# A decoder layer on eight cores: a new front of the kernel, first maxima in another bank, a ternary column sum in one pass, and new instruction orders

## The chip, the cores and the metric

The kernel runs on one Trainium2 chip, on all 8 of its cores. Each core works on its own eighth of the batch, eight sequences, and the cores exchange nothing. The time is the device time in microseconds (us) of the slowest core. The kernel before takes 207.5 us, the median of three runs (207.37 to 207.72).

## The reference

For each of 64 sequences of 256 tokens by 256 features the reference computes three blocks, each with a residual and a layer norm without weights behind it:

- causal self-attention with 16 heads of 16 features: `q = x @ Wq.T + bq`, `k`, `v` likewise, softmax of `q k / 4` under a causal mask, times `v`, then `@ Wp.T + bp`;
- attention of a single head over a context of 77 rows, with keys and values the same: `softmax(h ctx^T - 1e9 * above_diagonal) ctx`;
- a matrix of ternary weights: `scale = max(mean(|W|), 1e-5)`, `w = clip(round(W / scale), -1, 1)`, and `h @ (w * scale).T`.

All of it is in fp32 with small tolerances. The kernel therefore splits operands into a high part (fp32r, a rounded fp32) and a low part, the rest, and adds three passes: high by high, low by high, and high by low.

## The kernel before, in words

Every engine executes a list of steps written out by hand (`ORDER`): a word is a step, `*4` repeats it. The steps wait for one another through semaphores, and an engine never overtakes its own list. What counts is therefore the place of a step in its engine's list as much as its cost.

For one sequence the steps on TensorE are: `qk` twice (12 fp32r matmuls each: queries and keys of one half of the heads, written to bank `ps_head`), `v` (12 matmuls, same bank), eight steps `s`, `mT` twice (transposes of the row maxima, bank `ps_head`), `av` four times, then the tail steps `proj`, `h1T`, `score`, `pT`, `xav`, `h2T`, `ffn`, which use one of two banks `ps_tail`, by the parity of the sequence.

A step `s` does two things side by side. It writes the scores of head pair m to `ps_max` (VectorE then reads the row maxima from there, `maxr`), and it writes the transposed scores of pair m-5, less their maxima, to `ps_st` (ScalarE takes the exponential from there, `exp`; GpSimd then puts zeros above the diagonal, `sel`). Step `s` m waits until `maxr` m-1 is done, since `ps_max` has room for one pair. There are 64 pairs on a core and so 69 steps `s`; they are the beat of the kernel, and everything else on TensorE stands between two of them.

The maxima of four pairs go through `least` (VectorE), `negmax` (GpSimd), `mT` (TensorE) and `nmT` (ScalarE) before the first `s` that subtracts them.

From the second sequence on, queries and keys are split into parts (`hi` on ScalarE, `lo` on GpSimd), and SyncE moves them by eight DMAs (`stk`) into the stacked tiles from which `s` reads (`q_stack`, `k_stack`, `k_cross`). SyncE issues in its list's order, loads and stores included.

At the front TensorE executes matmuls on a tile of zeros: `ramp` (13 of 512 columns, `WARM_START`), and `warmA` (one each, bank `ps_av`) where it would wait. The first `xT`, the transposed input, is split on ScalarE and VectorE; the weights come in five DMAs of 256 KB, the first two holding queries and keys together for one half of the heads, and are split in the same way (`w_hi`, `w_lo`). The masks are built by GpSimd and copied to three other groups of partitions by three small DMAs (`copy_masks`), for which SyncE waits in its list.

For the last sequence the tail works on halves, and two quantities are prepared: the mean over features of the context, and the column sums of the ternary matrix (`wf_sum`), which let a norm be applied after a matmul. In the kernel before both sums are written to `ps_head` by step `sums`, near the end, with plain fp32 operands.

The lines: `three_passes` L823 (matmuls L827), `stay_warm` L841 (L843), `mT` L930, `s` L969, L975, L979 and L991, `av` L1036, `maxr` L678, `exp` L539, `sel` L401, `lo` L415, `stk` L344 and L346, `w_hi` L485, `w_lo` L634, `xT_hi` L494, `kq` L505 and L506, `sums` L1077 and L1080, `norm2` L570, `ynT_hi` L548.

## Time and profile before

| what | value |
|---|---|
| median of three runs | 207.5 us |
| the profiled execution, its own time | 206.15 us |
| its span, on its slowest core (core 1) | 204.4 us |
| spans of the eight cores | 202.0 to 204.4 us |
| TensorE busy | 189.2 us, 93% of the span |
| VectorE, ScalarE, GpSimd busy | 147.3, 133.3, 132.4 us |

The span runs from a core's first to its last instruction. The busy time of TensorE counts each matmul until its modelled end, so short waits between two matmuls are hidden in it. Averages over the whole span hide three stages: the front until the beat of `s` runs evenly, the long middle, and the tail after the last `s`.

### The profile page before, as it was taken

To read this page: it belongs to the slowest core of one execution; us is meant where nothing else is said; L and a number is where in the kernel's file an instruction comes from. 1 tells how busy PE (TensorE), PEld (TensorE's weight loads), DVE (VectorE), ACT (ScalarE), POOL (GpSimd) and SP (SyncE) were. 2 spreads that over 40 slices of the span, in tenths; PEclk is the share of its full clock that TensorE was granted. 3 is DMA by queue.
4 is the path that set the end of the run, shared out by engine and by line. 5 is a ranking of instruction groups with operands and counts; after the bars stand their busy time and mean duration, and the time that the engine had idled before them with its cause. 6 is when DMAs were issued, how large, how long until landed. Compare 5 with 4: busy or idle time off the path is not lost. (4 is left out here: it accounts for less than half of the span.)

```text
span 204.4 us, 6872 instructions; the slowest of 8 cores (202.0 to 204.4 us)
## 1 busy us (share of the span) xinstructions
PE 189.2 (93%) x2636; PEld 146.4 (72%) x2636; DVE 147.3 (72%) x384; ACT 133.3 (65%) x269; POOL 132.4 (65%) x236
## 2 busy tenths in 40 slices
PE   7999999999899999999999799999999999998860
PEld 2688568667777878788888588888876688776540
DVE  5453543757778478788886549968779997679994
ACT  3545534557639786697776627796967576787742
POOL 7250319937995984585949936998654979844332
PEclk9999999999999999999999969999999999999995
DMA  5830334457876365106358552155464200111004
GB/s 135 217 96 28 82 75 91 94 119 169 208 200 148 82 134 123 38 17 140 75 113 214 139 128 57 30 128 169 103 132 112 72 3 0 55 53 56 0 0 154
DMA packets 20962, 20.37 MB, mean 100 GB/s; under 512 B 2681, under 2 KB 19266, under 8 KB 20930
## 3 DMA queue, kind: packets, MB, share of 16 engines
q1 hardware_dynamic: 20930, 19.94, 40.7%
q8 instruction: 21, 0.34, 0.8%
q14 instruction: 11, 0.09, 0.2%
HBM read 6.77 MB, written 2.10 MB: 43 GB/s over the span
## 5 line engine op out<-in xcount | busy, mean ns | idle before, releaser
L678 DVE TENSOR_REDUCE rowmax<-ps_max 128x6 f32<-128x768 f32 x64 | 60.8, 950 | 35.8 <-PE ps_max L975 35.7
L539 ACT ACTIVATE probs<-ps_st 128x768 f32<-128x768 f32 x64 | 51.7, 808 | 30.9 <-PE ps_st L991 30.6
L401 POOL TENSOR_SCALAR_AFFINE_SELECT probs<-probs 128x512 f32<-128x512 f32 x64 | 39.9, 645 | 10.5 <-ACT probs L539 10.5
L969 PE MATMUL ps_max<-k_stack,q_stack 32*128 32x256 f32 x224 | 31.5, 298 | 3.7 <-DMA k_cross<-qk_parts 1.5
L979 PE MATMUL ps_st<-q_stack,k_stack 32*128 32x256 f32 x224 | 31.5, 299 | 0.0
L969 PEld LDWEIGHTS ps_max<-k_stack,q_stack 32*128 32x128 f32 x224 | 21.4, 182 | 14.1 <-DVE rowmax L678 4.9
L464 POOL TENSOR_TENSOR rstd<-vareps,neg_half 128x2 f32<-128x2 f32 (+1 forms) x27 | 17.9, 664 | 17.5 <-DVE negmean L760 14.1
L969 PE MATMUL ps_max<-k_cross,q_stack 32*128 32x256 f32 x224 | 25.7, 274 | 0.0
L1036 PE MATMUL ps_av<-probs,v_ext 128*32 128x128 f32 (+1 forms) x512 | 25.2, 330 | 0.2 <-POOL probs L401 0.2
L979 PE MATMUL ps_st<-q_stack,k_cross 32*128 32x256 f32 x224 | 25.3, 273 | 0.0
L991 PE MATMUL ps_st<-negmax_t,pick 2*128 2x256 bf16 (+3 forms) x256 | 22.1, 248 | 0.0
L415 POOL TENSOR_TENSOR qk_parts<-qk_full,qk_parts 128x512 fp32r<-128x512 f32 x14 | 17.9, 1276 | 6.3 <-ACT qk_parts L515 6.3
L969 PEld LDWEIGHTS ps_max<-k_cross,q_stack 32*128 32x128 f32 x224 | 21.6, 184 | 0.0
L979 PEld LDWEIGHTS ps_st<-q_stack,k_stack 32*128 32x128 f32 x224 | 20.8, 182 | 0.9 <-issue 0.7
L979 PEld LDWEIGHTS ps_st<-q_stack,k_cross 32*128 32x128 f32 x224 | 21.0, 184 | 0.0
L1036 PEld LDWEIGHTS ps_av<-probs,v_ext 128*32 128x32 f32 x512 | 14.0, 109 | 9.0 <-issue 2.7
L827 PE MATMUL ps_head<-xT_hi,wqk_hi 128*128 128x256 f32 x64 | 19.7, 308 | 0.4 <-DVE wqk_lo L634 0.2
L559 ACT ACTIVATE h<-h,shift,rstd 128x256 f32<-128x256 f32 x32 | 17.6, 593 | 3.0 <-POOL shift L469 2.7
L975 PE MATMUL ps_max<-mask_rows 32*128 32x256 bf16 x128 | 18.5, 279 | 0.0
L827 PE MATMUL ps_head<-xT_lo,wqk_hi 128*128 128x256 f32 x64 | 18.0, 281 | 0.0
L827 PE MATMUL ps_head<-xT_hi,wqk_lo 128*128 128x256 f32 x64 | 18.0, 281 | 0.0
L827 PEld LDWEIGHTS ps_head<-xT_hi,wqk_hi 128*128 128x128 f32 x64 | 12.0, 188 | 3.4 <-issue 3.4
(163 smaller groups left out, 513.5 us busy)
## 6 DMA issues: line engine op xcount, KB each, us to landing
q_stack<-qk_parts SPq DMA_DIRECT2D x28, 128.0 KB, 2.4
k_stack<-qk_parts SPq DMA_DIRECT2D x28, 128.0 KB, 2.4
k_cross<-qk_parts SPq DMA_DIRECT2D x56, 64.0 KB, 2.1
xT_raw<-in_xT SPq DMA_DIRECT2D x8, 256.0 KB, 3.3
xt<-in_x SPq DMA_DIRECT2D x8, 256.0 KB, 3.6
out<-o_sb SPq DMA_DIRECT2D x7, 256.0 KB, 2.2
w_raw<-in_weights SPq DMA_DIRECT2D x5, 256.0 KB, 4.5
ctx_sb<-in_ctx SPq DMA_DIRECT2D x8, 77.0 KB
```

Of the source, the lines that this page charges most:

```text
L401: pool.affine_select(out=part, in_=part, compare_op=ALU.is_ge, fill=0.0, base=0, pattern=[[0, 4], [1, P]], channel_multiplier=-1).then_inc ...
L415: pool.tensor_tensor(out=qk_parts[:, b, :, 1, :], in0=qk_full[:, b], in1=qk_parts[:, b, :, 0, :].bitcast(F32), op=ALU.subtract).then_inc(f ...
L464: pool.tensor_tensor(out=rstd[:, b, ln, ts], in0=vareps[:, b, ln, ts], in1=neg_half[:, ts], op=ALU.pow).then_inc(rstd_ok[ln], inc)
L539: act.activation(probs[:, g % 2, r].rearrange("p b h q -> p h b q"), ps_st[:, :].rearrange("p (h b q) -> p h b q", h=2, b=4)[:, :, 0:3], A ...
L559: last = act.activation(z, z, ACT.Identity, bias=shift[:, b, ln, t:t + 1], scale=rstd[:, b, ln, t:t + 1])
L678: dve.tensor_reduce(rowmax[:, g % 2, r // 2, 2 * (r % 2):2 * (r % 2) + 2, 1:4], ps_max[:, :].rearrange("p (h w) -> p h w", h=2)[:, :, 0:3 * P]
L827: last = pe.matmul(dst, a, m, start=(c == 0 and at == 0), stop=(c == EC - 1 and at == len(passes) - 1), skip_group_check=(end - first < EC))
L969: return pe.matmul(ps_max[:, 512 * h + at:512 * h + at + keys.stop - keys.start], q[:, queries], key[:, keys], start=start, stop=False, sk ...
L975: return pe.matmul(out_blocks, mask_rows[at, 0, :], mask_rows[at, 1, :].unsqueeze(1) .to_broadcast([HW, 2, P]), start=False, stop=True, sk ...
L979: return pe.matmul(ps_st[:, 512 * h + at:512 * h + at + queries.stop - queries.start], key[:, keys], q[:, queries], start=start, stop=Fals ...
L991: return pe.matmul(ps_st[:, 512 * h + at:512 * h + at + queries.stop - queries.start], pick[odd_head][rows, :], negmax_t[rows, s // 4 % 2, ...
L1036: last = pe.matmul(ps_av[HW * j:HW * j + HW, a * S:a * S + (S if kb == 0 else P)], v_ext[:, n % 2, 1 - kb, R * c + 2 * j + a, :], probs[:, ...
```

## The change

- The first pair of weight loads becomes three: queries of the first half of the heads (128 KB), keys of it (128 KB), and the second half as before (256 KB). SyncE issues the first of them ahead of the first `xT`. The second `xT` and the weights of `v` are issued behind `copy_masks` instead of ahead of it.
- The high part of the first `xT` is made by VectorE (`x0_hi`, a new step) instead of ScalarE.
- The first `qk` (`first_qk`) waits for each piece by itself: high by high for queries and then for keys, then the low part of `xT`, then the low parts of the weights.
- The first two groups of maxima (sequence 0) are transposed into `ps_tail[0]` instead of `ps_head`; so the first `mT` no longer waits for the second `v` to be copied out. The sum of absolute weights moves to `ps_tail[1]`.
- The column sums of the ternary matrix move out of `sums` to a new step `wftot`, after the 21st step `s`, with an fp32r matrix of ones: two matmuls in `ps_tail[1]`. `ctxc` on VectorE waits for `sums` directly.
- `WARM_START` goes from 13 to 8, `warmA` from 18 to 10, `warmC` from 13 to 11.
- All five orders are written anew. The first 16 gaps between steps `s` on TensorE change most: the second `qk` moves behind the first `s`, the first `v` behind the second, the second `v` from behind the fourth to behind the sixth, and `bias_row` in front of the ninth. Later on, single steps move by one to three gaps.

The core of the diff, with the tensor and sync orders:

```diff
-WARM_START = 13
+WARM_START = 8
 "tensor":
-        "ramp qk warmA*4 qk s v s qk s qk s v s mT abs_sum warmA*2 s warmA*4 s warmA*4 s warmA*4 s mT bias_row s qk s "
-        "av s av s mT av s qk s av s v s mT av s qk s av s proj mT s qk s av s av h1T s v s score mT proj s pT qk s "
+        "ramp qk warmA*4 s qk s v s qk s qk s abs_sum mT warmA*2 s v s warmA*4 s bias_row s mT qk s av s av s*2 mT av s "
+        "qk s av s v s mT av s qk s av s proj s mT wftot qk s av s av v h1T s proj mT score s qk pT s av*2 s h1T xav "
...
 "scalar":
-        "xT_hi w_hi*3 kq*2 xT_hi v_copy xT_hi kq w_hi kq hi*2 v_copy nmT xT_hi exp*4 nmT exp kq exp hi exp*2 nmT exp kq "
+        "w_hi*3 kq xT_hi w_hi kq v_copy kq hi kq nmT exp v_copy hi exp xT_hi w_hi exp xT_hi exp nmT exp kq hi exp*3 nmT "
...
 "vector":
-        "xT_lo w_lo*3 maxr abs_part maxr*3 least maxr tern_scale maxr tern_sign maxr*2 least maxr*4 least y maxr "
+        "w_lo x0_hi xT_lo w_lo*2 maxr w_lo maxr*3 abs_part least maxr tern_scale maxr*3 least bias_copy tern_sign*2 "
...
 "gpsimd":
-        "xT_lo qB*2 lo negmax*2 lo xT_lo sel*4 xT_lo sel*2 lo negmax sel div sel*3 div negmax lo sel xT_lo sel*2 "
+        "xT_lo qB*2 negmax lo*2 xT_lo negmax sel*3 xT_lo sel lo sel*3 negmax bias*2 sel div sel*2 div negmax lo sel*2 "
...
 "sync":
-        "load_xT load_w*2 load_vecs load_w load_xT copy_masks load_bp load_w*2 load_xT*2 stk*3 load_xT load_x*2 "
-        "load_ctx*3 stk load_x*2 load_xT stk load_xT stk*4 load_xT load_ctx*2 load_x*2 stk load_ctx stk*2 load_x*2 "
-        "stk*2 store load_ctx*2 store*8 ",
+        "load_w load_xT load_w*2 load_vecs copy_masks load_xT load_w load_xT load_w load_bp load_w load_ctx*3 load_xT "
+        "load_x*3 stk load_xT stk*4 load_x load_xT*2 stk*2 load_xT load_x stk load_ctx*2 stk load_x stk*2 load_x stk "
+        "load_x stk*2 load_ctx*2 store load_ctx store*8 ",
...
+        def maxima_bank(n):
+            return (ps_head if n > 0 else ps_tail[0])[:, :].bitcast(BF16)
...
+            def first_x_high(n, k):
+                dve.wait_ge(xT_in[0], D)
+                dve.tensor_copy(xT_hi[:, 0], xT_raw[:, 0]).then_inc(first_xT_hi_ok, 1)
...
+            def wf_total(n, k):
+                pe.wait_ge(tern_ok, 1)
+                pe.wait_ge(bias_ok, 1)
+                for c in range(EC):
+                    last = pe.matmul(ps_tail[1][:, E:2 * E], ones_r[:, :], wfT[:, c, :], start=(c == 0), stop=(c == EC - 1))
+                last.then_inc(mm_wf, 1)
...
+            def first_qk(n, k):
+                pe.wait_ge(first_xT_hi_ok, 1)
+                pe.wait_ge(w_hi_ok, 1)
+                passes(0, wqk_hi, xT_hi, True, False)
+                pe.wait_ge(w_hi_ok, 2)
+                passes(1, wqk_hi, xT_hi, False, False)
+                pe.wait_ge(first_xT_lo_ok, 1)
+                passes(0, wqk_hi, xT_lo, False, False)
+                passes(1, wqk_hi, xT_lo, False, False)
+                pe.wait_ge(w_lo_ok, 1)
+                passes(0, wqk_lo, xT_hi, False, True)
+                pe.wait_ge(w_lo_ok, 2)
+                passes(1, wqk_lo, xT_hi, False, True).then_inc(mm_qk, 1)
...
             def mT(n, c):
-                if g == 0:
-                    pe.wait_ge(v_ok, 2)
-                elif g == 1 or n == B - 1:
+                if g == 1 or n == B - 1:
                     pe.wait_ge(nmT_ok, g)
...
             def sums(n, k):
-                for c in range(EC):
-                    last = pe.matmul(ps_head[:, 256:256 + E], ones[:, :], wfT[:, c, :].bitcast(F32), start=(c == 0),
-                                     stop=(c == EC - 1))
```

Later in its list `norm2` on ScalarE moves too: of its first three, two stood behind `exp` 47 and 49 and one behind `exp` 61, now they stand behind `exp` 55, 57 and 61, and the fourth, which stood behind the last `exp`, is at 61 as well.

## Rows read from the trace of the kernel before

**Rows 1.** The view of the cores: span and mean granted clock.

```profile
core 0: 203.4 us, clock 0.996
core 1: 204.4 us, clock 0.981
core 5: 204.4 us, clock 0.982
```

**Rows 2.** Waits of TensorE from 40 to 165 us: total, times, longest.

```profile
PE ps_max L969 <- DMA k_cross<-qk_parts: 1.5, 2, 1.2
PE ps_max L969 <- DVE rowmax L678: 0.9, 4, 0.2
```

**Rows 3.** Stretches: length, busy PE, PEld, DVE, ACT, POOL, clock, DMA share, GB/s.

```profile
100.00:164.00 64.00, 61.64 (x1022) 49.19 (x1020) 50.63 (x126) 45.58 (x94) 46.90 (x80) 0.97 0.50 117
177.00:204.40 27.40, 18.93 (x141) 13.56 (x140) 21.20 (x83) 16.83 (x44) 11.44 (x27) 0.92 0.15 49
```

**Rows 4.** Timelines of cores 1, 7 and 0, TensorE, front: start, duration, operation.

```profile
1.24 5.07 PE L843 MATMUL ps_st<-idle 128*128 128x512 bf16 x13 [1.24 <-DVE idle L611]
1.24 4.37 PE L843 MATMUL ps_st<-idle 128*128 128x512 bf16 x13 [1.24 <-DVE idle L611]
1.24 5.73 PE L843 MATMUL ps_st<-idle 128*128 128x512 bf16 x13 [1.24 <-DVE idle L611]
```

**Rows 5.** Timeline of core 1, front: loads and splits.

```profile
3.88 0.63 ACT L494 ACTIVATE xT_hi<-xT_raw 128x512 fp32r<-128x512 f32 x1 [1.81 <-DMA xT_raw<-in_xT]
3.97 1.84 SPq L332 DMA_DIRECT2D mask_rows<-mask_rows  x3
4.54 0.69 DVE L282 TENSOR_TENSOR xT_lo<-xT_raw,xT_hi 128x512 fp32r<-128x512 f32 x1 [0.86 <-ACT xT_hi L494]
5.02 0.63 ACT L485 ACTIVATE wqk_hi<-w_raw 128x512 fp32r<-128x512 f32 x1 [0.51 <-DMA w_raw<-in_weights]
6.49 0.63 ACT L485 ACTIVATE wqk_hi<-w_raw 128x512 fp32r<-128x512 f32 x1 [0.84 <-DMA w_raw<-in_weights]
```

**Rows 6.** DMAs to landing: of the mask copies, then of the weights.

```profile
DMA to landing us min/median/max: 3.3/3.7/4.2
DMA to landing us min/median/max: 3.7/4.5/4.8
```

**Rows 7.** Timeline of core 1, front: key copy, second `qk`, first `s`.

```profile
8.59 0.47 ACT L506 ACTIVATE k_all<-ps_head,vecs 128x256 f32<-128x256 f32 x1
9.20 0.36 PE L827 MATMUL ps_head<-xT_hi,wqk_hi 128*128 128x256 f32 x1
10.80 0.92 PE L969 MATMUL ps_max<-k_all,q_all 16*128 16x256 f32 x8
```

**Rows 8.** Timeline of core 1, VectorE: `maxr` 0, 4, 5 and 12.

```profile
11.87 0.96 DVE L678 TENSOR_REDUCE rowmax<-ps_max 128x6 f32<-128x768 f32 x1 [3.33 <-PE ps_max L975]
22.44 0.96 DVE L678 TENSOR_REDUCE rowmax<-ps_max 128x6 f32<-128x768 f32 x1 [1.45 <-PE ps_max L975]
24.53 0.96 DVE L678 TENSOR_REDUCE rowmax<-ps_max 128x6 f32<-128x768 f32 x1 [0.81 <-PE ps_max L975]
40.22 0.96 DVE L678 TENSOR_REDUCE rowmax<-ps_max 128x6 f32<-128x768 f32 x1
```

**Rows 9.** Timeline of core 1 around 110 us: `lo`, loads, TensorE's wait, `proj`.

```profile
104.37 1.28 POOL L415 TENSOR_TENSOR qk_parts<-qk_full,qk_parts 128x512 fp32r<-128x512 f32 x1
107.79 2.04 SPq L326 DMA_DIRECT2D xt<-in_x  x2
117.55 0.38 PE L969 MATMUL ps_max<-k_stack,q_stack 32*128 32x256 f32 x2 [1.22 <-DMA k_cross<-qk_parts]
119.00 0.41 PE L827 MATMUL ps_tail<-wp_lo,ynT_hi 128*128 128x256 f32 x1
```

**Rows 10.** Timeline of core 1 near the end: the column sums, and ScalarE.

```profile
169.72 1.07 PE L1080 MATMUL ps_head<-wfT,ones 128*128 128x256 f32 x4
180.89 1.08 ACT L570 ACTIVATE o_sb<-o_sb,shift,rstd 128x256 f32<-128x256 f32 x2
```

More of the change, by code:

```diff
@@ L238, in decoder_layer @@
         STACK_DMAS = 8
-        w_in = [sem(f"w_in{i}") for i in range(5)]
+        w_in = [sem(f"w_in{i}") for i in range(6)]
         vecs_in, bp_in, mask_in = sem("vecs_in"), sem("bp_in"), [sem(f"mask_in{j}") for j in range(3)]
@@ L812, in h2T_low @@
                                   op=ALU.subtract).then_inc(h2T_lo_ok, len(halves(n, k)))
-            run("vector", dict(w_lo=w_low, xT_lo=lambda n, k: split_x(dve, n), abs_part=abs_part, tern_scale=tern_scale,
+            run("vector", dict(x0_hi=first_x_high, w_lo=w_low, xT_lo=lambda n, k: split_x(dve, n), abs_part=abs_part, tern_scale=tern_scale,
                                tern_sign=tern_sign, tern_join=tern_join,
@@ L893, in qk @@
                     pe.wait_ge(v_ok, 1)
+                elif n == 2 and c == 0:
+                    pe.wait_ge(v_ok, 2)
                 elif n > 1:
@@ L1136, in _ @@
                                xav=xav, h2T=h2_T, ffn=ffn, abs_sum=abs_sum, bias_row=bias_row, first_proj=first_proj,
-                               sums=sums, ramp=ramp, warmA=warm_early, warmV=warm_between,
+                               sums=sums, wftot=wf_total, ramp=ramp, warmA=warm_early, warmV=warm_between,
                                warmC=warm_late))
```

102 lines of the change are left out of this document (58 added, 44 removed), and 36 rows, old and new, of the table ORDER.

## The prediction

> **What bounds the kernel now.** I read the cores first, then the waits of TensorE, then stretches, then the front and the end as timelines.
>
> The cores [rows 1]: spans of 203.4 to 204.4 us, and the two slowest, 1 and 5, have a mean clock of 0.98 where the others have 0.99 or more. So about 1 us of the slowest core is a loss of clock that not every core has.
>
> The waits of TensorE in the long middle [rows 2]: in 125 us it waits 1.5 us for a stack DMA and 0.9 us for `maxr`. The stretch from 100 to 164 us has it busy 61.6 of 64 us [rows 3]. The middle is bound by TensorE; the other engines are at 70 to 80%. Moving a step of TensorE there gives nothing by itself; only work removed, a wait removed, or an earlier start counts. In the tail (from 177 us) TensorE is busy 18.9 of 27.4 us and VectorE 21.2: a chain through all engines, with VectorE closest to its limit.
>
> The front is different. Rows 8 give the beat by the starts of `maxr`: number 0 starts at 11.87, number 4 at 22.44, number 5 at 24.53, number 12 at 40.22 us. From 4 to 5 it takes 2.1 us, though only a transpose and two fillers stand between the steps. That is the floor of a beat in the front: about 1.05 us from the start of `s` until its maxima can be read, 0.96 us for `maxr`, and a signal. From 0 to 4 it is (22.44 - 11.87) / 4 = 2.64 us, as each gap holds a `qk` or a `v` of 12 matmuls. Twelve matmuls take 10.80 - 9.20 - 0.2 (signal) = 1.4 us [rows 7], 0.117 us each. So work up to 1.05 us in a gap is free in the front and a `qk` costs 0.55 us. Before, the gaps behind `s` 5, 6 and 7 hold only fillers (four `warmA` each): three gaps in which about 1 us of useful work could stand free.
>
> **The change, part by part, against the execution's own 206.15 us.** Its span is 204.4 us, so 1.75 us lie around it; the median of the runs is 1.35 us above it. I sum changes in the span and take them off the median.
>
> *Part 1, the first `qk`.* Before, `xT` is in at 3.88, the first weights (256 KB) at 5.02, the second at 6.49 [rows 5]. The first `qk` waits for all of `w_lo` and its keys are copied out at 8.59 + 0.47 = 9.06 [rows 7]. After, in order of issue: 128 KB (queries), 256 KB (`xT`), 128 KB (keys), 256 KB. The same bytes are in when the keys' half is in, so I take 5.0 for it, 4.4 for `xT`, 3.4 for the queries' half, and 6.45 for the second half of the heads. A high part of half size takes about 0.4 us (0.63 for the whole [rows 5]), on ScalarE until 5.45. VectorE makes the high part of `xT` from 4.4 to 5.0 and the low part until 5.7 (0.69 [rows 5]), then the second low weight until 6.15. The last two of the 12 matmuls end at 6.4 instead of about 8.0. But ScalarE's list has `w_hi*3` ahead of `kq`: the third, 6.45 to 7.08, holds the copies. They end at 7.08 + 0.9 = 8.0, 1.05 us earlier than before. The gain of the split is bounded by 1.6 (the matmuls) and 0 (if the masks decide, next).
>
> *Part 2, the first `s` ahead of the second `qk`.* It needs the masks. `copy_masks` is issued from 3.97 for 1.84 us [rows 5], after GpSimd has built them, in both kernels; a copy lands 3.3 to 4.2 us after issue [rows 6]. The two that `s` 0 needs are in at about 8.3. So `s` 0 starts at 8.4 instead of 10.80 and `maxr` 0 at 9.45 instead of 11.87: 2.4 us earlier.
>
> *Part 3, what is queued behind the masks.* SyncE issues the second `xT` at 5.85 and the weights of `v` at 6.3, and both were issued before 3.6 in the kernel before. With 3.7 to 4.8 us to land [rows 6] the weights of `v` are in at 10.0 to 11.1. ScalarE's list has their `w_hi` ahead of the second `kq`, and behind that wait stand `kq`, the second `v_copy` and all else: TensorE's `v` waits for that `kq`. With 10.6: `w_hi` until 11.2, `kq` until 12.0, then `v` from 12.1. Without this wait `kq` would end at 11.6 (`qk` from 9.3 to 10.7, copies 0.9). It costs 0.4, between 0 and 0.9.
>
> *Part 4, the beat to `maxr` 12.* `maxr` 1 at 12.0 (behind the second `qk`), `maxr` 2 at 14.7 (`v`), 3 at 17.3, 4 at 19.9 (a `qk` each, 2.6). `abs_part` (0.68 + 0.57 us, worked out from the front's timeline as about 1.25) stands between `maxr` 3 and 4 on VectorE, ends at 19.5 and fits. `maxr` 5 at 22.0 (floor), 6 at 24.6 (the second `v` in the gap), 7 at 26.7 (floor, fillers), 8 at 29.2 (`bias_row`, 1.3 us: 2.5), 9 at 32.0 (`mT` and `qk`: 2.8), then 10, 11, 12 at the floor: 38.3. Before it is 40.22 [rows 8]. At this point both kernels have done the same steps on TensorE (five `qk`, two `v`, two `av`, `bias_row`, two `mT`; the counts of the two lists agree). The head gives 1.9 us; by the bounds of parts 1 to 3, 1.0 to 2.5. Here the fillers removed count nothing by themselves: they stood beside `maxr`. The first maxima no longer wait for the second `v`; that wait is what allowed the move, and it has no other price.
>
> *Part 5, a cold front.* The 13 `ramp` matmuls take 5.07 us on core 1 and 5.73 on core 0 [rows 4]; at 1.2 GHz 512 columns take 0.427 us, so 11 or more of the 13 ran at the lower level, and the clock rose between 5 and 6 us, on core 0 after 6. Eight end at 1.24 + 8 x 0.427 = 4.66, and the first real pass comes at 5.0 to 5.5: a gap of 0.3 to 0.8 us before the rise. If the rise does not slip, the ten passes before it take 0.213 instead of 0.117: 0.5 us, hidden behind the third `w_hi`. If it slips by some us on a core, `qk` ends at 7.6, four fillers take 1.7 (0.427 each) and `s` 0 starts at 9.3 instead of 8.4, and the second `qk` takes 2.6 instead of 1.4: 1.9 us in all. I take 0.5 lost, out of 0 to 1.9. The Trainium skill, "TensorE: Matmul & The Clock Gate", Part 1 ("The HAM clock gate"), says that the number of slow matmuls at a kernel's start differs from run to run, as it depends on a phase that does not start with the kernel; with rows 4 the trace agrees (5.07 and 5.73 us for the same 13). By that rule the slowest of eight cores would often be one that pays the full 1.9, and the sum below would be 1.4 less.
>
> *Part 6, the wait at 117 us.* `lo` for this stack ends at 104.37 + 1.28 = 105.65, but SyncE is issuing an `xT`, two contexts and, at 107.79, two `x` for 2.04 us [rows 9]; the stack follows at 109.9, takes 5 us to issue, and TensorE waits 1.22 us at 117.55. In the new sync list only one `load_x` stands in front of this stack and the contexts have gone early. The stack lands some 5 us sooner; 1.2 goes. What is late next is another stack: counting gaps between the `sel` that `lo` stands behind and the `s` that reads, the old list has 11 or 10 at its tightest and the one for `s` 52 just made it; the new one has 10 for `s` 56, with a `load_x` in front that waits for `z0` of sequence 4. By my walk that stack lands at 142.4 and is read at 143.4. I take 1.1 gained, out of -1.0 to 1.5 (all of rows 2).
>
> *Part 7, the clock after the wait.* On core 1 the `proj` behind it runs at half clock (0.41 us a matmul instead of 0.28 [rows 9]): 12 x (0.213 - 0.117) = 1.15 us. Cores 1 and 5 have it, 0 has not, at a span 1.0 us shorter [rows 1]. Without the wait it has no cause that I can see. But other cores set the time then: 0.5, out of 0 to 1.0.
>
> *Part 8, the column sums.* The four plain passes take 1.07 us at 169.72 [rows 10], 0.85 of issue, in a gap of 2.3 us. Without them the gap falls to what `exp` allows, about 1.9: 0.4 gained (0 to 0.85). `wftot` adds two matmuls of 0.117 in a full gap: 0.25 lost.
>
> *Part 9, the tail.* Before, ScalarE runs a `norm2` at 180.89 for 1.08 us [rows 10] ahead of the second `ynT_hi`, which starts at 181.87 though `ynT` is there at 181.3. After, that `norm2` is at an earlier place. The chain gains 0.5 there; VectorE takes part of it back. I take 0.5, out of -0.5 to 1.0. The other moves of the middle (an empty gap behind `s` 11, `av` pairs that move by a gap or two) I cost at nothing, as sums of gaps are the same within 0.3; the cover is that nearly every gap holds more than the 0.86 us of one `av`.
>
> Sum: 1.9 - 0.5 + 1.1 + 0.5 + 0.4 - 0.25 + 0.5 = 3.65 us. The profiled execution would be 202.5 us and the median 207.5 - 3.7 = 203.8.
>
> **Rivals.**
>
> *The front stays cold (part 5).* For: the gap before the rise, and eight cores of which the slowest counts. Against: the gap is at most 0.8 us, and core 1's rise came with little more behind it than the eight matmuls. 1.4 less: 205.2.
>
> *The middle gives back what the front gains.* The beat reaches the middle 1.9 us earlier, but stacks, `exp` and `sel` come in new orders; with 0.2 us more in each of ten gaps the 1.1 and 0.5 of parts 6 and 7 go, and half of the rest. For: stacks that just land in time. Against: the stretch is bound by TensorE, whose work is the same. 206.2.
>
> *Slower: one stack late, with the clock behind it.* Place: the stack for `s` 56, behind a `load_x` that waits for `z0`. The row of now prices it: 1.2 us of wait was followed by 1.15 us at half clock. A new wait of w and the clock behind it undo the sum once w + 1.15 is over 3.65, so from w = 2.5 on; with my walk's slack of 1.0 the stack must land 3.5 us later than I have it. At w = 3.5: 203.8 + 3.5 + 1.15 = 208.5.
>
> *It does not do what it says.* The masks land later than 8.3, or the weights of `v` at 12, and `maxr` 12 comes no earlier; with the middle even: 207.3.
>
> **How the numbers follow.** Forecast 0.59, within 202.3 to 204.9; cold front 0.17; middle gives back 0.11; slower 0.10; no effect 0.03. About 0.2% (0.4 us) is what a measurement tells from no change. Faster: 0.59 + 0.17 + 0.11 less a little = 0.86; within: 0.04; slower: 0.10. The range reaches down to 202.0 (parts 4, 6 and 9 at their good ends) and up to 206.6, which takes in both middle cases.
>
> **What the changed kernel's profile would show.** `maxr` 0 at about 9.5 and `maxr` 12 near 38.3 us; the `ramp` of eight in 3.4 us, and whether the first `qk` and `warmA` run at 0.12 or 0.21 us a matmul; ScalarE waiting for the weights of `v` ahead of `kq`; no wait of TensorE for `k_cross` over 0.3 us and a clock of 1.00 from 100 to 164 us; the last `s` some 3 us earlier than before. It would be wrong if a new wait for a stack stands in TensorE's list, if `maxr` 12 is later than 39.5, or if from the last `s` to the end it takes longer than before.

## The result, and the profile of the changed kernel

The changed kernel takes 212.1 us, the median of four runs (209.61 to 214.82); the kernel before, run beside it on the same chip, takes 207.6 us (207.37 to 211.11). The ratio is 1.0138, 95% interval 1.0082 to 1.0194. The whole interval lies above 1, so the kernel is slower, though by less than 2%; 203.8 us had been forecast (a ratio of 0.982), and 212.1 lies outside the range of 202.0 to 206.6, as does 1.0138 times 207.5, which is 210.4. (Ratios here are of fast runs only and are left out where those are too few, while medians, ranges and the shares of cores below hold every run; a slow run is one in which one die is over 1% longer than the other at a lower clock, or which takes over 1.5% more than the fastest of its kernel, and without them the shares keep their order, with 11 of 16 for the changed kernel, 6 of 16 for e1 and 4 of 24 for e2.)

The profiled execution took 209.61 us. First the view of the cores, all eight, to be read against [rows 1]:

```profile
core 0: 207.9 us, clock 0.967
core 1: 204.9 us, clock 0.982
core 2: 205.8 us, clock 0.967
core 3: 202.5 us, clock 0.982
core 4: 206.5 us, clock 0.967
core 5: 204.5 us, clock 0.974
core 6: 207.8 us, clock 0.957
core 7: 203.8 us, clock 0.972
```

Before, two cores stood at 0.98 and the rest at 0.99 or above. Now no core is above 0.982. TensorE's clock has two levels, 2.4 GHz (granted 1.00) and 1.2 GHz (granted 0.50); a "fall" below is a stretch at the lower one. Falls after 195 us, where the stream is thin in every kernel, are not counted. The clock lost in a fall is its length times 0.5, in us.

| place | before | changed |
|---|---|---|
| around 118 to 122 us | cores 1 and 5 (1.7 each) | none |
| around 38 to 48 us | none | cores 0, 2, 4, 6, 7 (3.4 lost on each) |
| around 168 to 180 us | none | cores 0 to 5 (1.7 each), core 6 (3.4) |
| 23 to 27 us | none | core 5 (1.7) |

The front is what the prediction said, on the six cores whose clock rose early. Timeline of core 3 (TensorE, VectorE, ScalarE: start, duration, operation, and the idle time before it), to be read against [rows 5, 7 and 8]:

```profile
5.30 0.42 ACT L496 ACTIVATE wqk_hi<-w_raw 128x256 fp32r<-128x256 f32 x1 [1.77 <-DMA w_raw<-in_weights]
6.57 0.63 ACT L496 ACTIVATE wqk_hi<-w_raw 128x512 fp32r<-128x512 f32 x1 [0.85 <-DMA w_raw<-in_weights]
7.63 0.47 ACT L518 ACTIVATE k_all<-ps_head,vecs 128x256 f32<-128x256 f32 x1
8.24 0.92 PE L1018 MATMUL ps_max<-k_all,q_all 16*128 16x256 f32 x8
9.31 0.96 DVE L695 TENSOR_REDUCE rowmax<-ps_max 128x6 f32<-128x768 f32 x1 [1.39 <-PE ps_max L1024]
10.86 0.63 ACT L496 ACTIVATE wv_hi<-w_raw 128x512 fp32r<-128x512 f32 x1 [1.07 <-DMA w_raw<-in_weights]
12.36 0.36 PE L844 MATMUL ps_head<-wv_hi,xT_hi 128*128 128x256 f32 x1 [0.51 <-ACT k_all L518]
20.28 0.96 DVE L695 TENSOR_REDUCE rowmax<-ps_max 128x6 f32<-128x768 f32 x1 [0.67 <-PE ps_max L1024]
38.72 0.96 DVE L695 TENSOR_REDUCE rowmax<-ps_max 128x6 f32<-128x768 f32 x1
```

These are the high parts of the keys' weights and of the second half of the heads, the key copy (it ends at 8.10), `s` 0, `maxr` 0, the split of the weights of `v` behind the masks, the first `v`, `maxr` 4 and `maxr` 12.

Now the loss. Stretches of 4 us of cores 3 and 7 (busy PE, PEld, DVE, ACT, POOL, then the granted clock). The kernel before on core 3:

```profile
34.00:38.00 4.00, 3.79 (x72) 2.91 (x74) 1.19 (x3) 2.26 (x5) 4.00 (x6) 1.00 0.64 138
38.00:42.00 4.00, 3.65 (x78) 2.40 (x78) 3.17 (x6) 1.90 (x3) 2.99 (x6) 1.00 0.44 89
```

The changed kernel, core 3 and then core 7:

```profile
30.00:34.00 4.00, 3.41 (x59) 2.62 (x60) 2.34 (x3) 1.98 (x5) 2.84 (x4) 1.00 0.60 140
34.00:38.00 4.00, 2.80 (x63) 2.01 (x60) 3.43 (x5) 2.26 (x4) 3.14 (x4) 1.00 0.42 89
38.00:42.00 4.00, 3.85 (x72) 2.94 (x68) 2.58 (x4) 1.90 (x3) 3.92 (x7) 1.00 0.64 136
...
34.00:38.00 4.00, 2.80 (x64) 2.01 (x60) 3.30 (x5) 2.38 (x4) 3.02 (x4) 1.00 0.29 61
38.00:42.00 4.00, 3.91 (x62) 2.50 (x61) 1.75 (x3) 1.09 (x2) 3.92 (x7) 0.62 0.53 114
42.00:46.00 4.00, 4.00 (x40) 3.58 (x34) 0.96 (x1) 0.81 (x1) 1.22 (x2) 0.53 0.30 63
```

Around 34 to 38 us TensorE is busy 2.80 of 4 us on both cores: here lies the gap behind `s` 11 that the new order leaves empty, and the next `s` waits for `maxr` in it, as TensorE's timeline of core 3 shows (all eight cores have this wait, at 0.99 us):

```profile
37.71 0.39 PE L1018 MATMUL ps_max<-k_stack,q_stack 32*128 32x256 f32 x2 [0.99 <-DVE rowmax L695]
```

Core 7 falls at 38.9 us, right behind it, and core 3, with the same stream, does not. `maxr` 12 to 16 takes 8.8 us on cores 1, 3 and 5 and 11.6 to 11.7 us on the five that fell: 3.4 us of lost clock cost 2.9 us.

Near 170 us stands a wait that the kernel before does not have: in its list of waits from 165 to 177 us TensorE has none. The timeline of core 3 of the changed kernel:

```profile
161.00 0.69 DVE L761 BATCH_NORM_STATS2 bnst<-o_sb 128x6 f32<-128x256 f32 x2
161.61 0.94 DVE L695 TENSOR_REDUCE rowmax<-ps_max 128x6 f32<-128x768 f32 x1
168.08 0.58 PE L844 MATMUL ps_tail<-wp_hi,ynT_hi 128*128 128x256 f32 x1 [0.71 <-POOL ynT_lo L459]
```

The first two show `stats2` in front of `maxr` 63, the last the wait of 0.71 us ahead of a `proj`; all eight cores have it, at 0.71 to 0.73. Seven of them fall: on cores 1, 3 and 5 the clock drops while the wait still lasts, on the others 0.4 to 1.2 us behind it. The clock there, kernel before and changed kernel, core 3:

```profile
167.00:170.00 3.00, 3.00 (x33) 2.33 (x33) 2.57 (x11) 1.28 (x3) 2.87 (x5) 1.00 0.00 0
170.00:173.00 3.00, 3.00 (x36) 2.59 (x32) 1.56 (x9) 2.56 (x5) 3.00 (x6) 1.00 0.00 0
```

```profile
167.00:170.00 3.00, 2.29 (x19) 2.06 (x16) 0.98 (x9) 3.00 (x7) 2.73 (x7) 0.67 0.00 0
170.00:173.00 3.00, 3.00 (x34) 2.49 (x37) 1.72 (x6) 1.16 (x3) 1.21 (x1) 0.76 0.50 175
```

From the starts of `maxr` on the slowest core of each profile (core 1 before, core 0 after) the whole difference comes out:

| stretch | before, core 1 | changed, core 0 | difference |
|---|---|---|---|
| start to `maxr` 12 | 40.2 | 40.1 | -0.1 (front cold on this core; core 3 has -1.5) |
| `maxr` 12 to 16 | 8.9 | 11.7 | +2.8 (fall) |
| `maxr` 16 to 60 | 109.0 | 107.6 | -1.4 (stack wait and fall at 118 us gone) |
| `maxr` 60 to 63 | 6.3 | 7.6 | +1.3 (`maxr` 63 behind `z2`, `y` and `stats2`) |
| `maxr` 63 to the end | 40.0 | 40.9 | +0.9 (fall; core 7, without one, has 39.5) |
| span | 204.4 | 207.9 | +3.5 |

### The profile page after: what moved, and what is told of

Same layout as the page of the kernel before. It is cut to its first block and busy times, and to the rows that moved or that the text cites. A ratio compares the mean times of both kernels' runs of the same rounds, so it can differ in the third digit from the quotient of the medians.

```text
span 207.9 us, 6840 instructions; the slowest of 8 cores (202.5 to 207.9 us)
## 1 busy us (share of the span) xinstructions
PE 190.0 (91%) x2615; PEld 147.8 (71%) x2619; DVE 148.4 (71%) x386; ACT 132.9 (64%) x269; POOL 133.4 (64%) x236
## 5 line engine op out<-in xcount | busy, mean ns | idle before, releaser
L412 POOL TENSOR_SCALAR_AFFINE_SELECT probs<-probs 128x512 f32<-128x512 f32 x64 | 40.7, 655 | 13.4 <-ACT probs L551 13.2
L1018 PE MATMUL ps_max<-k_stack,q_stack 32*128 32x256 f32 x224 | 32.6, 303 | 4.9 <-DVE rowmax L695 2.6
L1018 PEld LDWEIGHTS ps_max<-k_stack,q_stack 32*128 32x128 f32 x224 | 22.2, 187 | 15.6 <-issue 6.3
L1028 PE MATMUL ps_st<-q_stack,k_stack 32*128 32x256 f32 x224 | 32.3, 306 | 0.3 <-ACT probs L551 0.3
L1018 PE MATMUL ps_max<-k_cross,q_stack 32*128 32x256 f32 x224 | 26.7, 278 | 0.0
L1085 PE MATMUL ps_av<-probs,v_ext 128*32 128x128 f32 (+1 forms) x512 | 26.1, 335 | 0.0
L426 POOL TENSOR_TENSOR qk_parts<-qk_full,qk_parts 128x512 fp32r<-128x512 f32 x14 | 17.9, 1280 | 10.4 <-ACT qk_parts L527 10.4
L1018 PEld LDWEIGHTS ps_max<-k_cross,q_stack 32*128 32x128 f32 x224 | 22.5, 189 | 0.0
L1028 PEld LDWEIGHTS ps_st<-q_stack,k_cross 32*128 32x128 f32 x224 | 21.7, 190 | 0.0
L844 PE MATMUL ps_head<-xT_hi,wqk_hi 128*128 128x256 f32 x60 | 18.9, 315 | 0.3 <-ACT negmax_t L543 0.3
L448 POOL TENSOR_TENSOR y_div<-y_raw,rden 128x256 f32<-128x256 f32 x16 | 9.9, 621 | 8.2 <-DVE rden L715 8.2
```

The costliest lines, as they stand in the source:

```text
L412: pool.affine_select(out=part, in_=part, compare_op=ALU.is_ge, fill=0.0, base=0, pattern=[[0, 4], [1, P]], channel_multiplier=-1).then_inc ...
L426: pool.tensor_tensor(out=qk_parts[:, b, :, 1, :], in0=qk_full[:, b], in1=qk_parts[:, b, :, 0, :].bitcast(F32), op=ALU.subtract).then_inc(f ...
L844: last = pe.matmul(dst, a, m, start=(c == 0 and at == 0), stop=(c == EC - 1 and at == len(passes) - 1), skip_group_check=(end - first < EC))
L1018: return pe.matmul(ps_max[:, 512 * h + at:512 * h + at + keys.stop - keys.start], q[:, queries], key[:, keys], start=start, stop=False, sk ...
L1028: return pe.matmul(ps_st[:, 512 * h + at:512 * h + at + queries.stop - queries.start], key[:, keys], q[:, queries], start=start, stop=Fals ...
L1085: last = pe.matmul(ps_av[HW * j:HW * j + HW, a * S:a * S + (S if kb == 0 else P)], v_ext[:, n % 2, 1 - kb, R * c + 2 * j + a, :], probs[:, ...
```

## The experiments

The theory after this reading: the work was moved as planned, but light places in TensorE's stream (an empty gap, a short wait) bring falls that cost more than the front gains. Rival: the cold ramp or the new order of loads sets the slowest core. One execution shows one draw of the falls, so two more numbers stand beside each time: the cores that fell in the profiled execution, and, over all runs of the kernel, the cores whose mean clock was below 0.975 (of the kernel before: 1 of 56 on the first chip, 0 of 56 on the second, 9 of 56 on the third, 28 of 184 on the fourth; of the changed kernel 20 of 32, on the chip of the result). The changed kernel itself was not run again on these four chips; e3, e5, e7 and e15, which keep its empty gap, stand in for it there.

**First chip (before: 207.89, 206.93 to 209.74): fillers and ramp.**

```diff
 e1: changed kernel, TensorE (warmT and warmE are one idle matmul each, as warmA)
-"... s av s av s*2 mT av s "
+"... s av s av s warmT*4 s mT av s "
 e2: e1 and, in the gap of the proj near 168 us
-"s sums s proj h1T s "
+"s sums s warmE*4 proj h1T s "
 e3: changed kernel
-WARM_START = 8
+WARM_START = 13
 e4: kernel before, TensorE
-"warmA*2 s warmA*4 s warmA*4 s warmA*4 s mT bias_row"
+"warmA*2 s s warmA*4 s s mT bias_row"
```

> The changed kernel with four matmuls on zeros (512 columns each, 0.85 us in all, into the tail bank that is free there) in the one gap between steps s on TensorE that is empty, behind step 11. Clock theory: the half-clock stretch that five of eight cores show at 38 to 48 us in the changed kernel comes from that light stretch (TensorE busy 2.8 of 4 us from 34 to 38 us); with the fillers no core shows it, maxr 16 is at 47.5 us plus or minus 0.3 on every core that starts maxr 12 at 38.7, and the time falls from 1.014 of the kernel before to 1.000 to 1.006, since the slowest core loses only what it loses near 170 us. Rival (the new order of the middle is slower in itself, the clock only follows the load): the stretch stays at about 40 us or moves by a few us, time within 0.3% of the changed kernel's 1.014.

Measured: 211.54 us (208.3 to 214.25), ratio 1.0068 [0.9952, 1.0184]. Only one core of eight falls between 38 and 48 us, where five had, and its fall begins before the gap, at 34.6 us; all 8 have the one near 170 us, whose wait is untouched; 13 of 32 cores are below 0.975. On core 7, which fell at 38.9 us in the changed kernel, the four idle matmuls stand where it waited, and the same stretches read:

```profile
37.48 1.04 PE L860 MATMUL ps_tail<-idle 128*128 128x512 bf16 x4
34.00:38.00 4.00, 3.58 (x71) 2.48 (x64) 2.87 (x4) 2.69 (x6) 2.31 (x3) 1.00 0.46 98
38.00:42.00 4.00, 3.83 (x68) 2.45 (x67) 2.73 (x6) 1.72 (x4) 3.92 (x7) 1.00 0.51 111
```

One execution of eight cores would be thin evidence, but the later runs repeat it. With the gap behind `s` 11 empty (the changed kernel, e3, e5, e7, e15) 20 of 40 profiled cores are at half clock somewhere from 38 to 49 us; with it filled (e1, e2, e8, e9, e10) 1 of 40 is. So four matmuls that compute nothing take these falls away. The time alone would not say it; its interval is wide.

> As the kernel before this one in the call, and also four fillers (into ps_max, free by then) behind step 66, where the changed kernel's TensorE waits 0.7 us for ynT_lo ahead of proj and seven of eight cores then run at half clock for 3.4 us or more from 168 to 178 us. Clock theory: no stretch at half clock before 195 us on any core, all spans within 1.5 us of each other and near 201.5 to 203, ratio 0.985 to 0.995. Rival: the wait itself costs (0.7 us) and the clock falls all the same, ratio as in the first kernel of the call, within 0.3%.

Measured: 209.16 us (207.81 to 211.08), ratio 1.0029 [0.9943, 1.0116]. Near 170 us 2 of 8 cores fall instead of 7 or 8, and 6 of 32 are below 0.975. With both cures the changed kernel cannot be told from the one before, where 0.985 to 0.995 had been expected. Single falls came elsewhere (three cores between 14 and 28 us, one of them again at 80 us), which had not been expected.

> The changed kernel with WARM_START back at 13, nothing else. Cold-front theory: cores 0 and 1 of the changed kernel started maxr 0 at 11.1 us against 9.3 to 9.9 on the others, since the clock rose late behind the gap at 4.7 us; with 13 the ramp ends at 5.7 to 6.8 us, all cores start maxr 0 at 9.5 to 10.2, and maxr 12 is at 38.5 to 39.2 on all. The stretch at 40 us stays, so the time moves by 0 to -1.0 us only (ratio 1.009 to 1.014). Rival (the late start on those cores is a late load): cores at 11 us remain.

Measured: 212.6 us (210.78 to 215.01). `maxr` 0 comes at 9.8 to 10.6 us on every core, so no front is cold; 6 of 8 cores still fall near 40 us, 4 near 170 us, 24 of 32 are below 0.975. The long ramp makes the fronts warm and the time is no better than the 212.1 of the changed kernel, so the cold ramp is not what set it; the two were not run on the same chip.

> The kernel before without eight of its fillers, those in the gaps behind steps 5 and 7 (the four behind step 6 stay), nothing else. By the beat alone nothing changes: the fillers stand in time in which TensorE waits for maxr (floor 2.1 us). Clock theory: these light gaps bring a half-clock stretch of 3.4 or 6.8 us between 26 and 40 us on several cores, and the kernel before becomes 1 to 3 us slower (1.005 to 1.015). Rival (fillers are without worth there): same time within 0.2%.

Measured: 211.94 us (211.49 to 218.17), ratio 1.0167 [1.0066, 1.0268]. This is the mirror: eight fillers taken out of two gaps of the front, no work of value touched, and the kernel before loses 1.7% (0.7 to 2.7). 18 of 40 cores are below 0.975, and four of eight fell, between 25 and 43 us. Core 3:

```profile
22.00:26.00 4.00, 3.37 (x42) 2.21 (x41) 1.70 (x6) 1.89 (x4) 1.01 (x3) 1.00 0.43 93
26.00:30.00 4.00, 3.40 (x26) 1.91 (x26) 1.85 (x3) 1.23 (x2) 0.00 (x0) 0.50 0.48 104
30.00:34.00 4.00, 3.01 (x34) 2.12 (x36) 1.13 (x2) 0.81 (x1) 0.46 (x3) 0.50 0.02 4
34.00:38.00 4.00, 4.00 (x36) 2.80 (x30) 0.96 (x1) 1.08 (x2) 4.00 (x6) 0.50 0.36 78
38.00:42.00 4.00, 4.00 (x31) 3.44 (x26) 0.96 (x1) 0.81 (x1) 2.66 (x4) 0.50 0.55 121
```

The clock drops at about 26 us and stays down for over 16 us: 8.5 us of clock. In the kernel before, core 3 is busy 3.73 of 4 us from 22 to 26 and 4.00 from 30 to 34 us, where it is 3.37 and 3.01 here.

**Second chip (before: 206.49, 204.53 to 207.91): the end, the column sums, the loads.**

```diff
 e5: changed kernel, VectorE and GpSimd
-"z2 y stats2 maxr least h2T_lo z0 ynT stats0 aggr0 z2 ynT stats2 ..."
+"z2 y maxr stats2 least h2T_lo z0 ynT stats0 aggr0 ynT z2 stats2 ..."
-"sel*2 pow0 ynT_lo*2 pow2*2 bias"
+"sel*2 ynT_lo pow0 ynT_lo pow2*2 bias"
 e6: kernel before, column sums as in the change, in ps_tail[1]
-"s proj mT s qk s av s av h1T s"
+"s proj mT s wftot qk s av s av h1T s"
-"ynT_hi*2 h1T_copy v_copy xT_hi nmT exp softmax exp"
+"ynT_hi*2 h1T_copy v_copy xT_hi nmT exp wfsum softmax exp"
 e7: changed kernel, sync
-"load_vecs copy_masks load_xT load_w load_xT load_w "
+"load_vecs load_xT load_w copy_masks load_xT load_w "
 e8: e2, e5 and e7 together, WARM_START = 11, warmA*3 behind s 4, warmT behind s 10
```

> The changed kernel with three swaps near the end and no filler: VectorE reads maxr 63 ahead of stats2 and turns ynT ahead of z2, GpSimd does the first ynT_lo of sequence 6 ahead of pow0. Wait theory (the wait of TensorE for ynT_lo ahead of proj, 0.7 us, is what the clock falls behind at 168 to 178 us): the wait falls to 0.1 us or goes, maxr 63 comes 0.5 us earlier after maxr 60, the half-clock stretch there is gone on most cores, the stretch at 40 us stays, ratio 1.004 to 1.010. Rival (the light step sums, without its 0.85 us of plain fp32 passes, is what the clock falls behind): the wait goes, the stretch at 170 us stays on most cores, ratio 1.009 to 1.014.

Measured: 211.4 us (209.78 to 222.4), ratio 1.025 [1.0123, 1.0376]. The wait ahead of the `proj` falls from 0.72 to 0.26 us and one core of eight, not seven, falls near there. Core 1 has no fall at all and a span of 200.7 us, the shortest of any profile. Core 0 has none either, at 204.9 (its `maxr` 0 comes at 11.5 us, and it waits 1.34 us for a stack at 89 us). The others fall near 40 us (4 of 8), at 22 to 28, at 94 or at 156 us; 22 of 32 are below 0.975. The cure works in its place, and the time, expected at 1.004 to 1.010, does not follow.

> The kernel before with the column sums alone changed: one fp32r pass behind step 20, none in sums. By the beat: the gap of sums falls from 2.3 to about 1.8 us, 0.25 us are added at step 20, the time is 0.2 us shorter (ratio 0.998 to 1.000). Clock rival: with 0.85 us of work gone between 166 and 172 us some cores show half clock near 170 us (none of eight does in the kernel before) and the ratio is 1.002 to 1.008.

Measured: 211.3 us (209.67 to 212.85), ratio 1.0245 [1.0136, 1.0353], against my expectation. My own placing of the ScalarE copy made a wait. Core 2, timeline and stretches:

```profile
70.98 0.35 PE L828 MATMUL ps_tail<-wp_hi,ynT_hi 128*128 128x256 f32 x1 [1.63 <-ACT wf_sum L583]
72.16 0.42 PE L828 MATMUL ps_tail<-wp_hi,ynT_hi 128*128 128x256 f32 x1
...
66.00:70.00 4.00, 3.35 (x44) 2.88 (x43) 2.63 (x6) 3.46 (x8) 3.08 (x6) 1.00 0.23 73
70.00:74.00 4.00, 3.02 (x32) 2.83 (x34) 0.09 (x1) 1.51 (x6) 3.73 (x6) 0.76 0.48 101
```

All eight cores wait 1.63 us there. On core 2 a matmul goes from 0.28 to 0.42 us one microsecond after the wait; four of eight cores fall at 70 to 76 us. Three fall at 120 to 127 us as well, one at 42 and one at 172 us; 7 of 32 are below 0.975.

> The changed kernel with the second xT and the weights of v issued ahead of the mask copies (SyncE stands idle from 3.1 to 4.2 us there) and nothing else. Load theory: TensorE's wait of 0.3 to 0.8 us ahead of the first v goes on all cores, maxr 2 comes 0.4 us earlier after maxr 0 (5.1 instead of 5.5), maxr 0 stays at 9.3 to 9.9 on cores with an early clock; time down by 0.4 us or less, hidden by the clock's scatter. Rival (the loads slow the masks and the keys' half down): maxr 0 0.5 us or more later, nothing gained.

Measured: 213.08 us (211.18 to 228.99). `maxr` 0 comes at 10.4 to 11.1 us, as the masks land later; the wait for the weights of `v` is gone. That is what the rival had: by the start of `maxr` 0 the change's own order of loads is the better one. With 22 of 32 cores below 0.975 e7 neither brings nor cures falls that I could tell.

> All together: the changed kernel with the loads ahead of the masks, WARM_START 11, one more filler behind step 4, one behind 10, four behind 11, four behind 66, and the three swaps near the end. If the clock's falls are what turned the change into a loss and fillers hold it, six or more cores run without half clock between 12 and 195 us, undisturbed spans are near 201, and the ratio is 0.978 to 0.988. If the light stretches of sequence 0 (its steps s use 16 or 32 rows of the array) bring falls between 12 and 28 us whatever the fillers do, the ratio is 0.99 to 1.00.

Measured: 209.3 us (208.11 to 213.2), ratio 1.0155 [1.0051, 1.0259]; one core of eight fell, 7 of 32 below 0.975. It holds e7's later masks (TensorE waits 1.00 us for one at 9.5 us on core 0) and still loses to the kernel before on this chip, where 0.978 to 0.988 had been expected. So the change does not win here even with seven of eight profiled cores free of falls: the falls are not all of the loss.

**Third chip (before: 209.76, 205.98 to 226.31; no ratios).**

```diff
 e9: e1 and e5 together, and GpSimd "qB*2 lo negmax lo" for "qB*2 negmax lo*2"
 e10: e9, WARM_START = 13, warmA*3 behind s 4, warmE*4 behind s 66
 e11: kernel before, sync
-"load_xT load_ctx*2 load_x*2 stk load_ctx stk*2 "
+"load_xT load_ctx*2 stk load_x*2 load_ctx stk*2 "
 e12: e11, and column sums as in e6 with ScalarE "ynT_hi*2 wfsum h1T_copy v_copy"
```

> The changed kernel with the cures that each earlier run showed, and no more: four fillers in the empty gap behind step 11, the three swaps near the end, and on GpSimd the first lo ahead of the first negmax, so that the first stack is issued 1.5 to 2 us earlier (in the changed kernel TensorE waits 0.4 to 1.1 us for it at 30 us on cores 0, 1 and 2). Clock theory: half clock near 40 us and near 170 us on at most one core each; what is left stands between 12 and 28 us. Undisturbed spans 200.5 to 201.5. Ratio 0.995 to 1.008, as the slowest of eight cores still has one fall in the front. Rival (a fall avoided in one place comes back in another): share of cores with a mean clock under 0.975 stays above 0.4, ratio 1.010 to 1.020.

> As the first kernel of the call, with WARM_START 13, a third warmA behind step 4, and four fillers behind step 66. Clock theory: fewer falls in the front than in the first kernel, ratio 0.985 to 1.000, undisturbed spans 201 to 202 (the longer ramp costs 0.4 us of the front). Rival (the front falls because steps s of sequence 0 load 16 or 32 rows of the array): falls at 12 to 28 us on as many cores as before, ratio 1.000 to 1.010.

Measured: 209.03 us (206.58 to 210.7) and 210.25 us (208.54 to 210.95), with 7 and 6 of 32 cores below 0.975. Nothing falls near 40 us any more. e9 has falls at 155 to 160 us on three cores, at 170 to 174 on three and at 23 on one; the core that has none has a span of 201.7 us. e10 has one at 80 and one at 111 us.

> The kernel before with two load_x moved behind the stack that they stood in front of (the one for step 44), nothing else. This is part 6 and 7 of the prediction alone. Wait theory: the wait of 0.8 to 1.5 us at 117 us goes on all cores, no core shows half clock at 118 to 122 us (two of eight do), maxr 40 to 44 takes 8.9 us on all instead of up to 10.7, and the time falls by 0.8 to 2.0 us (ratio 0.990 to 0.996). Rival (the wait is hidden by what comes behind, or moves to the next stack): maxr 48 comes no earlier, ratio 0.998 to 1.002.

Measured: 206.38 us (204.87 to 209.51), 2 of 32 below 0.975. The wait at 117 us is gone on every core, and so is the fall behind it; one core falls at 11 us, behind a wait of 2.10 us ahead of the second `qk`. The waits of TensorE from 100 to 165 us on core 1, against [rows 2]:

```profile
PE ps_max L969 <- DVE rowmax L678: 0.5, 2, 0.2
PE ps_tail L1131 <- DVE h2T_lo L810: 0.2, 1, 0.2
PE ps_max L969 <- ACT negmax_t L531: 0.2, 1, 0.2
```

> As the third kernel of the call, with the column sums as one fp32r pass behind step 20 and their copy on ScalarE two steps earlier than in the run that showed TensorE waiting 1.6 us for it ahead of the second proj. Expected by the beat: that wait is 0 to 0.3 us, no half clock at 70 us, 0.4 us gained in the gap of sums and 0.25 lost at step 20, ratio 0.2 us below the third kernel. Rival (sums without its plain fp32 passes makes the clock fall at 170 us): half clock there on two or more cores and a ratio 0.003 to 0.008 above the third kernel.

Measured: 206.19 us (205.74 to 206.75); no core of eight fell before 197 us, and 0 of 32 had a clock below 0.975. The kernel before reached 205.98 us once on this chip, so neither e11 nor e12 is shown to be faster.

**Fourth chip (before: 209.85, 207.13 to 211.02 over 23 runs): what the first twelve left open.** e13 is e12 without the moved stack, so e6 with its copy two steps earlier. e14 is e12 again. e15 is the changed kernel with GpSimd's swap of e5 alone.

> The kernel before with the column sums as one fp32r pass, as in e6, but with the ScalarE copy of the sum directly behind the second ynT_hi instead of behind the next transposed maxima and exp. Theory (a short wait of TensorE brings half clock behind it): the 1.6 us wait ahead of the second proj goes, the half clock at 70 to 76 us with it, and the time is that of the kernel before or up to 0.5 us below it, where e6 was 2.4% slower: ratio 0.997 to 1.003. Rival (the pass itself, two more matmuls in a full gap and another bank, costs the time): still 1.5% or more slower, with half clock at 70 to 76 us or elsewhere on several cores.

Measured: 210.62 us (208.13 to 212.44, 12 runs), ratio 1.0055 [1.0, 1.011]. The wait and the falls at 70 to 76 us are gone from every core, so they were the copy's and not the pass's. What falls now falls behind a stack wait: near 118 us core 3 after 1.16 and core 6 after 1.50 us, while cores 1, 4 and 7 wait 1.04, 1.25 and 1.58 us and do not fall, and core 5 at 82 us after 1.30. 16 of 96 are below 0.975. But the kernel is not faster than before: the one-pass sums earn nothing that these runs can show. The cores with a clock of 0.985 or more have a mean span of 203.5 us, of the kernel before 203.0.

> The same kernel as e12: before, with the stack for s 44 ahead of two load_x and the column sums as one pass with its copy early. Expected if light places in TensorE's stream are what costs time: no core at half clock before 195 us, or one of eight, and a ratio of 0.990 to 0.998. Rival (the wait at 117 us was worth nothing, since other cores set the time): 0.998 to 1.003.

Measured: 209.27 us (206.49 to 212.02, 12 runs), ratio 0.9995 [0.9943, 1.0047]. 7 of 96 cores are below 0.975, half the share of the kernel before (28 of 184), but it is no faster that can be measured: eleven of the twelve runs still have a core at 205 us or more. Three of eight cores fell in its profile, where at most one had been expected: core 1 at 41 us around a stack wait of 1.70 us, cores 0 and 4 at 170 us. None of the 24 profiled cores of the kernel before and its versions with the plain sums (e4, e11) falls near 170 us, and three of the 32 with the one-pass sums do (e6, e12, e13, e14); that is too few to say whether the missing passes do it. What e12 showed on the third chip does not hold here.

> The changed kernel with one swap in GpSimd's order: ynT_lo ahead of pow0 near 167 us. Theory (the 0.7 us wait of TensorE ahead of that proj brings the half clock near 170 us, which 7 of 8 cores had): the wait falls below 0.3 us, half clock near 170 on at most 2 of 8 cores, and the time falls by 0.5 to 1.5 us, to some 210 to 211 us at the median; the falls near 40 us stay. Rival (the falls come from elsewhere in that stretch, from the swap of maxima and statistics on VectorE that e5 also had): 5 or more cores still at half clock near 170 us.

Measured: 211.57 us (210.99 to 214.05), ratio 1.0148 [1.0055, 1.024], 36 of 48 cores below 0.975. Both expectations missed. The wait only fell from 0.72 to 0.56 us, since VectorE's second `ynT` comes late, not GpSimd's `pow0`:

```profile
169.96 0.43 DVE L722 STREAM_TRANSPOSE ynT<-y_div 128x256 f32<-128x256 f32 x1
170.43 0.42 ACT L560 ACTIVATE ynT_hi<-ynT 128x256 fp32r<-128x256 f32 x1 [0.19 <-DVE ynT L722]
170.92 0.73 POOL L459 TENSOR_TENSOR ynT_lo<-ynT,ynT_hi 128x256 fp32r<-128x256 f32 x1 [0.34 <-ACT ynT_hi L560]
171.70 0.39 PE L844 MATMUL ps_tail<-wp_hi,ynT_hi 128*128 128x256 f32 x1 [0.56 <-POOL ynT_lo L459]
```

Four of eight cores fell there. Over the ten profiles of the changed kernel and its versions, the wait ahead of this `proj` and the cores that fell near it (168 to 181 us) go together:

| wait ahead of the `proj` | kernels | cores that fell |
|---|---|---|
| 0.71 to 0.79 us | changed, e1, e3, e7 | 7, 8, 4, 5: 24 of 32 |
| 0.54 to 0.56 us | e15 | 4 of 8 |
| 0.25 to 0.26 us | e5, e9 | 1, 3: 4 of 16 |
| filled | e2, e8, e10 | 2, 0, 0: 2 of 24 |

These are single executions, and e5 has two more swaps than e15, but they point one way.

The falls that "came elsewhere" have a place too. Over all seventeen profiles, 24 falls begin between 50 and 165 us. Fourteen stand within 3 us behind a wait of 0.88 to 1.55 us for a late stack, which only some cores of an execution have, four behind the 1.63 us of e6, and six, at 154 to 156 us, about 2 us behind two waits of 0.36 and 0.34 us that every core of the changed kernel and its versions has and no core of the kernel before (six of 80 fell). Of the waits for a stack in this stretch, 14 of 38 that last 0.8 us or more are followed by a fall, and none of 120 that last 0.3 to 0.8 us. One of them, core 6 of e5:

```profile
92.27 0.39 PE L1018 MATMUL ps_max<-k_stack,q_stack 32*128 32x256 f32 x2 [1.51 <-DMA k_cross<-qk_parts]
90.00:93.00 3.00, 1.49 (x29) 1.20 (x27) 0.70 (x4) 1.59 (x4) 2.92 (x6) 1.00 0.64 145
96.00:99.00 3.00, 3.00 (x30) 2.70 (x31) 2.66 (x6) 1.33 (x2) 0.64 (x1) 0.50 0.68 158
```

In the front, between 7 and 30 us, 14 of 64 cores of the changed kernel, e1, e2, e3, e5, e7, e9 and e15 fall, and 1 of 48 of the kernel before and its versions with the fillers left in; e8 and e10, with a longer ramp and one more filler behind `s` 4, have 0 of 16. No run changes these alone.

## Why the prediction was wrong, step by step

- **Parts 1 and 2, right on the warm cores.** On core 3 key copies end at 8.10 (said: 8.0), `s` 0 starts at 8.24 (8.4), `maxr` 0 at 9.31 (9.45); the six warm cores have `maxr` 0 at 9.3 to 9.9.
- **Part 3, right.** On core 3 the weights of `v` are in at 10.86 (10.6) and `v` starts at 12.36 (12.1).
- **Part 5, size wrong for the slowest core.** Cores 0 and 1 stayed cold: `s` 0 starts at 10.0 there and `maxr` 0 at 11.1, 1.8 us later than on core 3, where 0.5 was in the sum. The warm-up differs from core to core for the same matmuls; three lines of core 0, then the same four fillers on core 3:

```profile
1.25 3.59 PE L860 MATMUL ps_st<-idle 128*128 128x512 bf16 x8 [1.25 <-DVE idle L623]
4.46 0.81 PE L915 MATMUL ps_head<-xT_hi,wqk_hi 128*128 128x256 f32 x2
8.22 1.89 PE L860 MATMUL ps_av<-idle 128*128 128x512 bf16 x4
...
7.06 1.04 PE L860 MATMUL ps_av<-idle 128*128 128x512 bf16 x4
```

  By itself this would have given the rival's 205.2. The Trainium skill, "TensorE: Matmul & The Clock Gate", Part 1, says that the number of slow matmuls at a kernel's start differs from run to run; here it differs between the cores of one run, two of eight being slow, and core 0, the slowest of the profile, is one of them. e3, at 212.6 us with every front warm, shows no saving while the falls are there.
- **Part 4, right in its beat, and a failed step in it.** `maxr` 12 is at 38.5 to 39.2 on the warm cores (38.3), at 40.1 to 41.2 on the two cold ones and on core 5, which fell at 23 us. The step that failed is "the fillers removed count nothing by themselves: they stood beside `maxr`". Beside `maxr` they take no time from the beat, but they are part of what TensorE does, and e4 prices them in the kernel before: without eight of them it is 1.7% slower. The change put work where those fillers stood, and only core 5 fell there, so in it this step cost less than the one of part 9.
- **Part 6, right in size, not in every wait.** `maxr` 16 to 60 takes 1.4 us less on the slowest core, where parts 6 and 7 had 1.6. Behind 40 us TensorE waits at most 0.68 us for a stack on any core (0.67 at 130 us on core 0), where the kernel before has 0.76 to 1.50 us near 117 us on six of eight. But none over 0.3 had been forecast, and core 1 has a new one of 1.05 us at 31 us, for the first stack. On the new order's tightest stack e15 shows 0.74 us at 147.8 us on core 7, so the slack of 1.0 that I walked out was too large.
- **Part 7, right about this place, and the root of the miss.** The clock from 100 to 164 us is 1.00 on core 0, where it was 0.97 [rows 3]. I read the half clock at 119 us [rows 9] as the price of a wait, and wrote that without the wait "it has no cause that I can see". I never asked what other gaps of that size the new orders make. They make two on every core, behind `s` 11 and ahead of the `proj` near 168 us. The fall was also priced too low: 1.15 us for the `proj` alone, where a fall of 3.4 us costs 1.4 to 1.5.
- **Part 8, missed in size.** 0.15 gained was in the sum; e13 (1.0 to 1.011) and e14 show no gain.
- **Part 9, the failed step.** "The other moves of the middle (an empty gap behind `s` 11 ...) I cost at nothing": this named the very gap. It should have had a price of 2.9 us on the cores that fall there, five of eight. The tail's 0.5 is right where the clock holds (core 7: 39.5 us from `maxr` 63 to the end, before 40.0), and is outweighed by 1.3 us between `maxr` 60 and 63, where `maxr` 63 now stands behind three steps of VectorE (e5, which moves one of them, `stats2`, behind it, gets 0.6 of that back), and by the wait for `ynT_lo` that I did not look for in the new lists.
- **The rivals.** The one on the other side (a late stack with the clock behind it, 208.5) had the mechanism, wait and then half clock, but its place was wrong, and it took a wait of 2.5 us or more to undo the sum. The falls behind late stacks of 1.13 to 1.55 us in e2, e3, e5, e8 and e10 are its mechanism, on single cores.

Added up for the slowest core of each profile: 3.65 us less had been forecast and the table has 3.5 more, 7.15 apart. The two falls are 4.2 of it (2.8 and 1.4), the cold front 1.3 beyond the 0.5 in the sum, the later `maxr` 63 another 1.3, and parts 6 to 8 the last 0.35. So the falls are the largest term, and without them the forecast would still have missed by about 3 us.

The cores agree. Those with a clock of 0.99 or more have a mean span of 202.4 us in the changed kernel (four cores in its four runs) and of 203.1 in the profile of the kernel before (six cores): the change is worth 0.7 us, not 3.65. The cured versions do not show even that: at a clock of 0.985 or more e2 has 203.4 us where the kernel before has 203.2 on that chip, e8 203.1 where it has 202.2, e9 and e10 203.3 and 203.2 where it has 203.0. Their fillers, and e8's later masks, are in these.

What stays open: what makes one core fall and another not, with the same stream (cores 3 and 7 above); why stacks are late on single cores; and what e8 loses beside its one fall. No version here beats the kernel before by more than can be measured.

## What to carry to other kernels

In a stream that is over 90% busy, price each gap of TensorE twice: once for its time, and once for the clock behind it. Before an order is changed, list the gaps that become empty or thin and the waits that are new, not only those that go, and keep a filler in each until a profile of every core shows the clock at 1.00. With eight cores the slowest counts, so a fall that hits one core in eight is paid in most runs: in e14 7 of 96 cores are below 0.975, and eleven of twelve runs have a core at 205 us or more. The share of cores with a low clock over all runs shows a cause that four times do not, but it is not the time: e14 halves it and gains nothing.
